# Softplus's rounding step on ScalarE, and an eighth of the C products of a selective scan on GpSimd

## The diff under test

The step (1 + y) - 1 moves from GpSimd to ScalarE, as two passes with a bias of 1 and of -1, into two buffers in place of one. For states 4 and 12 of 16 (8 units of 64) the scan writes over its drive instead of into PSUM, GpSimd makes the C product four units later, behind the drive of that unit, and TensorE adds it four units late. Every wait on the products or the additions counts accordingly.

```diff
+    rem = sh.take("p (r s) -> p r s", 2 * BANK, r=2)
+    x_rows = sh.take(None, BANK)
+    dt_low, bc = x_rows[0:R], x_rows[R:R + 2 * NS]
+    minus = sh.take(None, 1)
...
+    POOL_N, LATE = (4, 12), 4
+
+    def on_pool(u):
+        return of_unit(u)[2] in POOL_N
+
+    def weighed_before(u):
+        return sum(on_pool(k) for k in range(HALF)) * (u // HALF) + sum(on_pool(k) for k in range(u % HALF))
+
+    def wait_weighted(eng, u):
+        if on_pool(u):
+            eng.wait_ge(pool_weighted, weighed_before(u) + 1)
+        else:
+            eng.wait_ge(weighted, u - weighed_before(u) + 1)
+
+    order = [k for p in range(HALF) for k in ([] if on_pool(p) else [p]) + ([p - LATE] if p >= LATE and on_pool(p - LATE) else [])]
+    assert sorted(order) == list(range(HALF))
+
+    def wait_added(eng, u):
+        eng.wait_ge(added_up, u // HALF * HALF + order.index(u % HALF) + 1)
+
+    def states_of(u):
+        return drive[:, u % RD, :] if on_pool(u) else state(u)
...
-                eng.wait_ge(weighted, 2 * (v - RB) + 2)
+                wait_weighted(eng, 2 * (v - RB) + 1)
...
-        SOFT = 4
+        SOFT = 3
 
         def remainder(f, m):
             n = (f * M + m) * SOFT
-            eng.wait_ge(exped, f * M + m + 1)
-            eng.tensor_scalar(rem, ey[:, m, :], 1.0, 1.0, ALU.add, ALU.subtract).then_inc(soft, 1)
-            eng.wait_ge(soft, n + 1)
-            eng.tensor_tensor(rem, ey[:, m, :], rem, ALU.subtract).then_inc(soft, 1)
+            eng.wait_ge(minus_one, f * M + m + 1)
+            eng.tensor_tensor(rem[:, m % 2, :], ey[:, m, :], rem[:, m % 2, :], ALU.subtract).then_inc(soft, 1)
 
         def logarithm(f, m):
             n = (f * M + m) * SOFT
             eng.wait_ge(logged, f * M + m + 1)
+            eng.wait_ge(soft, n + 1)
+            eng.tensor_tensor(log_y[:, m, :], log_y[:, m, :], rem[:, m % 2, :], ALU.add).then_inc(soft, 1)
             eng.wait_ge(soft, n + 2)
-            eng.tensor_tensor(log_y[:, m, :], log_y[:, m, :], rem, ALU.add).then_inc(soft, 1)
-            eng.wait_ge(soft, n + 3)
             eng.tensor_tensor(dt[:, f % 2, m, :], dt[:, f % 2, m, :], log_y[:, m, :], ALU.add).then_inc(soft, 1)
 
         def dt_times_u(f, m):
             n = (f * M + m) * SOFT
             wait_taken(eng, use(f, CV + m))
-            eng.wait_ge(soft, n + 4)
+            eng.wait_ge(soft, n + 3)
             eng.tensor_tensor(dtu[:, f % 2, m, :], dt[:, f % 2, m, :], uc[:, f % 2, m, :], ALU.mult).then_inc(dtu_ready, 1)
+
+        def weigh(u):
+            eng.wait_ge(scanned, u + 1)
+            if u >= RW:
+                wait_added(eng, u - RW)
+            eng.tensor_tensor(hc[:, u % RW, :], drive[:, u % RD, :], bc_sb[:, u // 2 % RB, 1, :], ALU.mult).then_inc(pool_weighted, 1)
 
         def softplus(f, m):
             remainder(f, m)
@@ -515,11 +546,18 @@
             if p % HALF < 2:
                 eng.wait_ge(dtu_ready, g * M + m + 1)
             if u >= RD:
-                eng.wait_ge(scanned, u - RD + 1)
+                if on_pool(u - RD):
+                    wait_weighted(eng, u - RD)
+                    if (u - RD) // UNITS % 2 == 0:
+                        eng.wait_ge(carried, (u - RD) // UNITS // 2 * UNITS + (u - RD) % UNITS + 1)
+                else:
+                    eng.wait_ge(scanned, u - RD + 1)
             v = u // 2
             eng.wait_ge(bc_in[v % RB], 16 * (v // RB + 1))
             eng.tensor_tensor(drive[:, u % RD, :], dtu[:, g % 2, m, :], bc_sb[:, v % RB, 0, :], ALU.mult)\
                 .then_inc(drive_ready, 1)
+            if u >= LATE and on_pool(u - LATE):
+                weigh(u - LATE)
...
+        def rounded_part(f, m):
+            n = f * M + m
+            if n >= 2:
+                eng.wait_ge(soft, (n - 2) * 3 + 2)
+            eng.activation(rem[:, m % 2, :], ey[:, m, :], ACT.Identity, bias=1.0).then_inc(plus_one, 1)
+            eng.wait_ge(plus_one, n + 1)
+            eng.activation(rem[:, m % 2, :], rem[:, m % 2, :], ACT.Identity, bias=minus).then_inc(minus_one, 1)
...
         for m in range(M):
             step(0, m)
             exponential(0, m)
+            if m < 2:
+                rounded_part(0, m)
         for m in range(M):
             copy_z(0, m)
         gate_z(0)
@@ -658,17 +706,24 @@
             g, m, n = of_unit(u)
             p, f = u % UNITS, u // UNITS + 1
             if p % HALF < 2:
-                eng.wait_ge(soft, (g * M + m + 1) * 4)
+                eng.wait_ge(soft, (g * M + m + 1) * 3)
             if p == 0 and g % 4 == 0:
                 eng.wait_ge(a_ready, g // 4 + 1)
             if u >= ND:
-                eng.wait_ge(weighted, u - ND + 1)
+                if on_pool(u - ND):
+                    eng.wait_ge(scanned, u - ND + 1)
+                else:
+                    wait_weighted(eng, u - ND)
                 before, m0, n0 = of_unit(u - ND)
                 if before % 2 == 0:
-                    eng.activation(carry[:, n0, m0:m0 + 1], state(u)[:, BANK - 1:BANK], ACT.Copy).then_inc(carried, 1)
+                    eng.activation(carry[:, n0, m0:m0 + 1], states_of(u - ND)[:, BANK - 1:BANK], ACT.Copy).then_inc(carried, 1)
                     eng.wait_ge(carried, before // 2 * UNITS + (u - ND) % UNITS + 1)
             eng.activation(ps[:, DECAY + u % ND, :], dt[:, g % 2, m, :], ACT.Exp,
                            scale=a_neg[:, g // 4 % 2, m, n:n + 1]).then_inc(decay_ready, 1)
+            if p in (1, 7):
+                rounded_part(g, 2 + p // 7)
+            if f < SEGS and p in (49, 53):
+                rounded_part(f, (p - 49) // 4)
...
-                eng.wait_ge(added_up, u - RW + 1)
+                wait_added(eng, u - RW)
...
-            eng.tensor_tensor_scan(state(u), state(u), drive[:, u % RD, :], first,
+            eng.tensor_tensor_scan(states_of(u), state(u), drive[:, u % RD, :], first,
                                    ALU.mult, ALU.add).then_inc(scanned, 1)
             if u:
                 if u >= HALF + 1 and (u - 1) % HALF < 2:
                     gate_before(u - 1)
-                weigh(u - 1)
+                if not on_pool(u - 1):
+                    weigh(u - 1)
...
-            eng.wait_ge(weighted, u + 1)
-            eng.matmul(ps[:, Y + u % 2, :], sh.ident, hc[:, u % RW, :], start=False, stop=n == NS - 1).then_inc(added_up, 1)
+            for k in ([] if on_pool(u) else [u]) + ([u - LATE] if p % HALF >= LATE and on_pool(u - LATE) else []):
+                wait_weighted(eng, k)
+                eng.matmul(ps[:, Y + k % 2, :], sh.ident, hc[:, k % RW, :], start=False, stop=of_unit(k)[2] == NS - 1)\
+                    .then_inc(added_up, 1)
```

More of the change, by code:

```diff
@@ L334, in mamba @@
     log_y = sh.take("p (m s) -> p m s", M * BANK, m=M)
-    rem = sh.take(None, BANK)
-    dt_low = sh.take(None, BANK)
-    bc = sh.take(None, BANK)
+    rem = sh.take("p (r s) -> p r s", 2 * BANK, r=2)
+    x_rows = sh.take(None, BANK)
+    dt_low, bc = x_rows[0:R], x_rows[R:R + 2 * NS]
+    minus = sh.take(None, 1)
     RD, RW, RB = 8, 6, 8
@@ L363, in mamba @@
     exped, logged, soft = sh.sem("mb_exped"), sh.sem("mb_logged"), sh.sem("mb_soft")
+    plus_one, minus_one = sh.sem("mb_plus_one"), sh.sem("mb_minus_one")
     dtu_ready = sh.sem("mb_dtu_ready")
@@ L368, in mamba @@
     scanned, weighted, added_up = sh.sem("mb_scanned"), sh.sem("mb_weighted"), sh.sem("mb_added_up")
+    pool_weighted = sh.sem("mb_pool_weighted")
     gated, carried, x_done = sh.sem("mb_gated"), sh.sem("mb_carried"), sh.sem("mb_x_done")
@@ L430, in store_rows @@
             wait_taken(eng, use(f, XP))
-            eng.dma_start(bc_rows[f % 2], bc[0:2 * NS, :]).then_inc(bc_stored, 16)
+            eng.dma_start(bc_rows[f % 2], bc).then_inc(bc_stored, 16)
         def load_rows(v):
@@ L462, in pool @@
         eng.memset(eps, EPS).then_inc(eps_ready, 1)
+        eng.memset(minus, -1.0).then_inc(eps_ready, 1)
         eng.memset(zeros, 0.0).then_inc(zeros_ready, 1)
@@ L597, in rows_of_x @@
                 eng.wait_ge(bc_stored, 16 * f)
-            eng.activation(dt_low[0:R, :], ps[0:R, FRONT + k % NF, :], ACT.Copy)
-            eng.activation(bc[0:32, :], ps[R:R + 32, FRONT + k % NF, :], ACT.Copy).then_inc(taken[k % NF], 1)
+            eng.activation(dt_low, ps[0:R, FRONT + k % NF, :], ACT.Copy)
+            eng.activation(bc, ps[R:R + 32, FRONT + k % NF, :], ACT.Copy).then_inc(taken[k % NF], 1)
         def step(f, m):
@@ L631, in scalar @@
         exp_tables()
-        eng.wait_ge(eps_ready, 1)
+        eng.wait_ge(eps_ready, 2)
         deviation(0)
@@ L785, in vector @@
             wait_taken(eng, use_out(SEGS - 1, o))
-        eng.memset(rem[:, 0:1], 0.0).then_inc(x_done, 1)
+        eng.memset(rem[:, 0, 0:1], 0.0).then_inc(x_done, 1)
     def tensor(eng):
@@ L833, in dt_projection @@
             wait_bank_free(eng, k)
-            eng.matmul(bank(k), w_dt[0:R, m * P:(m + 1) * P], dt_low[0:R, :], start=True, stop=True).then_inc(front_done, 1)
```

(1 more changed line is left out.)

## The computation

```python
h = layer_norm(x); u, z = split(h @ in_w); u = silu(causal_conv(u))
dbl = u @ xw
dt = softplus(dbl[..., :64] @ dtw + dtb)
Bm, Cm = dbl[..., 64:80], dbl[..., 80:]
A = -exp(A_log)
dA  = exp(dt[..., None] * A)                  # decay
dBu = (dt * u)[..., None] * Bm[:, :, None, :] # drive
def step(h, inp):
    dA_t, dBu_t, C_t = inp
    h = dA_t * h + dBu_t
    return h, einsum('ben,bn->be', h, C_t)
y = scan(step) + u * D
x = x + (y * silu(z)) @ out_w
```

## The kernel as it stood

| | |
|---|---|
| device time, median of 3 | 4783.57 us (4777.32 to 4790.53) |
| the profiled execution's span | 4810.5 us |
| VectorE (DVE) busy | 3197.0 us, 66% |
| GpSimd (POOL) busy | 2265.1 us, 47% |
| ScalarE (ACT) busy | 2001.7 us, 42% |
| TensorE (PE) busy | 4110.7 us, 85% |

### Its profile

How to read it: one execution, slowest core, us unless ns; L and a number is a source line. 1 busy time by engine, 2 the same in 40 slices (tenths; PEclk the granted TensorE clock), 3 DMA queues, 4 the chain that set the end, 5 groups by cost and what they waited for, 6 DMA issues and landing times. The chain is left out here.

```text
span 4810.5 us, 50784 instructions
## 1 busy us (share of the span) xinstructions
PE 4110.7 (85%) x16032; PEld 2276.1 (47%) x16032; DVE 3197.0 (66%) x5216; ACT 2001.7 (42%) x3534; POOL 2265.1 (47%) x1928
## 2 busy tenths in 40 slices
PE   7888888888998888759858887999968999966998
PEld 2333333333333333224432336888833444655898
DVE  4999999999999999954466645444445554155433
ACT  5666566656565656432234451111112444222100
POOL 6888888888888888820021112444330111000320
PEclk9999999999999999979768898999977999988899
DMA  4555544554455544510062201000061320000000
GB/s 121 133 134 147 136 139 134 139 140 141 134 136 146 140 133 134 143 43 0 0 122 33 40 11 57 14 26 26 1 155 48 53 52 10 9 16 0 27 20 29
DMA packets 288996, 375.34 MB, mean 78 GB/s; under 512 B 100481, under 2 KB 131516, under 8 KB 288508
## 3 DMA queue, kind: packets, MB, share of 16 engines
q1 hardware_dynamic: 288764, 372.57, 30.4%
HBM read 343.80 MB, written 26.21 MB: 77 GB/s over the span
## 5 line engine op out<-in xcount | busy, mean ns | idle before, releaser
L521 POOL TENSOR_TENSOR arena<-arena 128x512 f32<-128x512 f32 x1024 | 1284.3, 1274 | 260.3 <-DVE psum L764 254.6
L764 DVE TENSOR_TENSOR_SCAN psum<-psum,arena 128x512 f32<-128x512 f32 x1024 | 1280.6, 1251 | 78.7 <-ACT psum L670 78.0
L871 PE MATMUL psum<-arena,base 128*128 128x512 f32 x2048 | 1083.9, 631 | 262.5 <-DVE arena L739 261.5
L670 ACT ACTIVATE psum<-arena 128x512 f32<-128x512 f32 x1024 | 699.5, 689 | 271.5 <-DVE arena L739 252.6
L871 PEld LDWEIGHTS psum<-arena,base 128*128 128x128 f32 x2048 | 348.5, 192 | 921.9 <-DVE arena L739 745.0
L739 DVE TENSOR_TENSOR arena<-psum,arena 128x512 f32<-128x512 f32 x1024 | 691.3, 675 | 0.0
L283 POOL TENSOR_TENSOR rounded<-arena,rounded 128x512 fp32r<-128x512 f32 (+2 forms) x181 | 315.9, 1751 | 791.8 <-DVE rounded L279 791.8
L289 PE MATMUL psum<-rounded 128*128 128x256 f32 (+1 forms) x1728 | 561.6, 325 | 33.1 <-DVE arena L1689 16.2
L290 PE MATMUL psum<-rounded 128*128 128x256 f32 (+1 forms) x1728 | 561.0, 325 | 0.0
L291 PE MATMUL psum<-rounded 128*128 128x256 f32 (+1 forms) x1728 | 560.3, 324 | 0.0
L1158 DVE TENSOR_REDUCE arena<-psum 128x1 f32<-128x512 f32 (+3 forms) x768 | 403.2, 555 | 199.6 <-PE psum L1221 139.1
(11 more groups left out here) (287 smaller groups left out, 5171.7 us busy)
## 6 DMA issues: line engine op xcount, KB each, us to landing
arena<-mb_bc_rows SPq DMA_DIRECT2D x512, 512.0 KB, 4.8
arena<-L_ffn_w SPq DMA_DIRECT2D x34, 512.0 KB, 4.4
arena<-f_parts SPq DMA_DIRECT2D x96, 128.0 KB, 6.5
arena<-l_parts SPq DMA_DIRECT2D x96, 128.0 KB, 6.4
l_v<-arena SPq DMA_DIRECT2D x16, 512.0 KB, 3.6
arena<-l_v SPq DMA_DIRECT2D x32, 256.0 KB, 4.4
f_parts<-arena SPq DMA_DIRECT2D x24, 256.0 KB, 2.4
l_parts<-arena SPq DMA_DIRECT2D x24, 256.0 KB, 2.4
```

The lines of the kernel that those rows point to most:

```text
L521: eng.tensor_tensor(drive[:, u % RD, :], dtu[:, g % 2, m, :], bc_sb[:, v % RB, 0, :], ALU.mult)\
L670: eng.activation(ps[:, DECAY + u % ND, :], dt[:, g % 2, m, :], ACT.Exp, scale=a_neg[:, g // 4 % 2, m, n:n + 1]).then_inc(decay_ready, 1)
L764: eng.tensor_tensor_scan(state(u), state(u), drive[:, u % RD, :], first, ALU.mult, ALU.add).then_inc(scanned, 1)
L871: eng.matmul(ps[:, Y + u % 2, :], sh.ident, hc[:, u % RW, :], start=False, stop=n == NS - 1).then_inc(added_up, 1)
```

## Forecast, written ahead of the run

VectorE was taken to set the pace: 75 us saved, less 16 for GpSimd, 5 for ScalarE and 26 for TensorE, gives 28 us, about 33 us with less waiting by ScalarE: 4750 us, range 4708 to 4805.

## Measured

The edit cost 0.76% of the run time.

The kernel with the change takes 4819.41 us (median of 6 runs, 4808.68 to 4830.12) against 4782.95 us before (median of 6). The ratio is 1.0076, with a 95% interval of 1.0054 to 1.0098: slower by 0.76%, about 36 us. The forecast was 4750 us, with a range of 4708 to 4805.

A forecast was written before the change was run, and what follows sets the result against it.

The forecast's parts named there:

- each product taken out is worth 0.59 us: On VectorE, 8 of 64 C products a segment removed: 4.7 us a segment, 75 us in 16 segments, at unchanged scan length.
- TensorE: 1.7 us a segment for two late additions: Two more additions between TensorE's two convolutions at the half's end cost 1.7 us a segment, 15 times, 26 us.
- GpSimd: 16 us: GpSimd's lead of eight units cut to about four ahead of softplus steps: 1 us a segment of new waits.
- its lead as the strongest way to a slower kernel: Loaded GpSimd with half its lead makes VectorE wait at softplus groups, 96 us instead of 16, ending at 4830 us.
- The trade of a product on VectorE (677 ns) for one on GpSimd (1271 ns): VectorE saves 0.59 us for each product removed; GpSimd gains 8 products a segment of about 1.27 us each.
- ScalarE: 5 us: ScalarE gains 4 passes in pairs, 8 instructions of about 0.6 us, mostly within its waits for VectorE: 5 us allowed.
- The 5 us of room for less waiting by ScalarE: ScalarE's decay now needs only the scan, so it may wait less: saving of 28 us raised to about 33 us.

## Review

### Why the prediction was wrong

The step at a unit is here the time from the start of its scan on VectorE to the start of the next, averaged over the 14 inner segments.

**The main cause.** VectorE was busy for 470 of the 500 us from 500 to 1000 us before the change, but most of what was taken from it came back as waits, and the additions that the change makes late lengthen a chain on TensorE that ends a half segment. From 600 to 1600 us VectorE waited 58.5 us before and 107.9 us after. In a segment 4.7 us of products were removed; 3.4 us of new waits at three places returned most of it, and the late additions cost 2.7 us on top. The rounding step is the smaller part: with the products moved to GpSimd and the rounding step left there the kernel took 4815.19 us against 4781.13 before (ratio 1.0070), which is nearly the whole change (1.0076); with the rounding step alone moved it took 4792.99 us (ratio 1.0022, interval 1.0003 to 1.0041).

**The step that failed: "each product taken out is worth 0.59 us", 75 us in all.** The size of one product was right: steps were 0.59 us shorter where one is gone and nothing new is waited for. That VectorE keeps it was not. With the eight products of a segment cut to one column, and no other cost, 69 us were freed and the kernel gained 25 us by its ratio (0.9947, interval 0.9928 to 0.9967), 20.3 us between the first and the last scan. VectorE waits at fixed places for work that the removed products don't shorten: the out-projection on TensorE (new wait of 1.08 us at unit 10), a block of 3.9 us with two table loads between two decays on ScalarE (1.08 us at unit 26), and the rows of the x-projection, copied by ScalarE once TensorE has made them (0.79 us at unit 43). The products of units 8, 9, 24 and 25, removed shortly ahead of the first two places, were returned there in full. Small waits before (58.5 us in 1000) show that VectorE is nearly the pace; they don't show how close the next chain is. The wait of 4.1 us for the out-projection in 1000 us, 8 times, was the sign that both ended together at unit 10, and any saving ahead of it only makes that wait longer: with the change it became 13.6 us.

**"TensorE: 1.7 us a segment for two late additions": right mechanism, too small.** At the end of the first half the steps at units 32 to 34 grew by 2.17 us a segment. With the two late additions cut to one column they grew by 1.3 us less; with work of zero weights in the idle stretch ahead of them, so that the granted clock stayed at 1.00, by 0.46 us less; 0.4 us stay open, and no run took away both at once. The clock's term was not in the sum: TensorE idled 2.12 us for want of the additions, and behind it the clock stood at 0.50 for 3.41 us. Another late pair, made around the step-size projection of unit 44, comes with 0.57 us a segment at unit 48 and was not in the sum either; no run isolates it. With 2.7 in place of 1.7 us this step is off by 16 us. That the place counts more than the lateness is shown by states 2 and 10 in place of 4 and 12, also four units late: the first half of a segment kept 1.8 of the 2.4 us removed there, the second lost 1.9 us, and the kernel took 4785.23 us against 4781.13, ratio 1.0002. One convolution moved behind the late additions only moved the wait from the product to the gate: 2025.5 us from first to last scan in both.

**"GpSimd: 16 us", and its lead as the strongest way to a slower kernel: not what happened.** VectorE had no wait for GpSimd from 600 to 1600 us, though the mean lead of a drive over its scan at unit 62 fell from 3.7 to 0.7 us. That GpSimd had this much room was in part luck: drives took 1095 ns in place of 1274 ns. But with the rounding step's one-column constant placed behind all other tiles, drives took 1270 ns again, and the kernel 4814.77 us (ratio 1.0076), no more. The trade of a product on VectorE (677 ns) for one on GpSimd (1271 ns) was as priced. The Trainium skill's GPSIMD Engine Reference, under Engine selection, has GpSimd about twice as slow for elementwise operations with two inputs; here it is 1.88 times. GpSimd's work did not slow the scans either: after the change a scan took 1251 ns while GpSimd worked (671 scans) and 1249 ns while it idled (188). The Trainium skill's SBUF — State Buffer, under Who interferes with whom, says that a VectorE instruction with at most one SBUF input, outside the 2-port perf modes, does not contend with GpSimd, and this trace agrees.

**"ScalarE: 5 us": about right.** The rounding step alone cost 5.0 us between the first and the last scan and 2.7 us ahead of the first, where nothing hides the two passes; its median says 0.2%, about 10 us, with a wide interval. The 5 us of room for less waiting by ScalarE didn't come: VectorE waited 58.9 us for decays from 600 to 1600 us, 39.9 us before.

Together a segment reads, after against before: eight products -4.7 us; new waits at units 10 to 16 +1.3 and at 26 +1.2; late additions +2.2 at the half's end and +0.6 at 48; ScalarE's rows +0.9 at 43; the rest, at units 53 to 62 and 3, +0.6. That is +2.1 us in each of the 14 inner segments.

### What to carry to other kernels

Before a saving on the busiest engine is counted in full, list the places in a period where it waits, even for a fraction of a microsecond, and ask of each chain that it waits for whether it gets shorter with the removed instruction; what is saved ahead of a chain that doesn't is returned there. Price it by cutting the instruction to one column before any of the work is moved: here 69 us were cut that way and 25 us were gained, where 75 were expected. Work made late on an in-order engine should land where that engine idles, not in front of its largest block: with states 2 and 10 moved in place of 4 and 12 the change cost nothing measurable (ratio 1.0002, interval 0.9983 to 1.0021), and gained nothing either.

### What the runs showed of the hardware

GpSimd's elementwise speed depended on where its operands lie. The one-column constant moved all tiles behind it by 4 bytes. With it ahead of them, a drive had one input at its old address and one input and the output moved by 4 bytes, and took 1095 ns; GpSimd's C product, with all three moved, took 1271 ns; with the constant behind all other tiles drives took 1270 ns again. With a 4-byte shift between one input and the other operands, the same multiplication took 14% less time. Only these arrangements were run; how it depends on the offset is open.

Short idle stretches of TensorE had a price after them. Behind waits of 2.12 and 0.65 us the granted clock was 0.50 for 3.41 us and six matmuls of 128x512 took 4.50 us in place of 2.74. With the gap filled by work of zero weights it stayed at 1.00 there. With states 2 and 10 on GpSimd the clock fell to 0.50 within a wait of 3.00 us, and the eight matmuls of the x-projection behind it took 5.26 us; in the kernel before, at full clock, they took 3.60 us. TensorE's timeline of the kernel with states 2 and 10 (L928 additions, L882 the x-projection):

```profile
1028.65 2.07 PE L928 MATMUL psum<-arena,base 128*128 128x512 f32 x2 [3.00 <-DVE arena L794]
1030.52 5.26 PE L882 MATMUL psum<-arena 128*96 128x512 f32 x8
```
